# Latent attention on one core: 64 rows instead of 41 in the score matmuls

**Profiler page.** How to read it: one execution, slowest core, us unless ns; L and a number is a source line. 1 busy time by engine, 2 the same in 40 slices (tenths; PEclk the granted TensorE clock), 3 DMA queues, 4 the chain that set the end, 5 groups by cost and what they waited for, 6 DMA issues and landing times. The chain is left out here.

```text
span 5247.9 us, 143424 instructions
## 1 busy us (share of the span) xinstructions
PE 4961.6 (95%) x46348; PEld 3103.1 (59%) x46348; DVE 3839.2 (73%) x8399; ACT 3594.2 (68%) x10738; POOL 3597.6 (69%) x4498
## 2 busy tenths in 40 slices
PE   7999999999999997899999997999999999999998
PEld 4666666666666663344444443666666666666665
DVE  5888878888788882455555555888878888788885
ACT  4888888888888882133333332888878878788785
POOL 6988888888888882211111123988888888888884
PEclk8999999999999996598988898999999999999998
DMA  2122122221212211000000001122121221212211
GB/s 74 47 58 52 45 60 50 56 54 47 58 49 60 50 47 20 5 3 3 3 3 3 3 3 48 48 51 59 45 60 48 53 56 44 60 48 56 53 45 34
DMA packets 296849, 217.73 MB, mean 41 GB/s; under 512 B 82028, under 2 KB 293608, under 8 KB 295144
## 3 DMA queue, kind: packets, MB, share of 16 engines
q1 hardware_dynamic: 296072, 208.01, 15.8%
HBM read 40.83 MB, written 1.05 MB: 8 GB/s over the span
## 5 line engine op out<-in xcount | busy, mean ns | idle before, releaser
L541 POOL TENSOR_TENSOR inv<-ssm,neg_half 128x8 f32<-128x8 f32 x768 | 1364.3, 1776 | 119.8 <-DVE ssm L860 55.3
L555 POOL TENSOR_TENSOR rot<-t 128x256 f32<-128x256 f32 x1536 | 1124.6, 752 | 335.8 <-DVE t L849 267.2
L732 ACT ACTIVATE prob<-ps,nmx,inv 128x96 f32<-128x96 f32 x3072 | 1288.1, 434 | 55.7 <-DVE nmx L846 44.0
L628 PE MATMUL ps<-w_qkv,xs 128*128 128x512 f32 x1536 | 874.3, 652 | 59.1 <-issue 28.8
L1361 ACT ACTIVATE ptl<-ps_l 128x1024 f32<-128x1024 f32 (+1 forms) x288 | 281.2, 977 | 707.9 <-PE ps_l L1222 560.3
L835 DVE TENSOR_REDUCE mx<-ps 128x4 f32<-128x384 f32 x768 | 424.5, 553 | 385.6 <-PE ps L655 382.9
L732 ACT ACTIVATION_READ_ACCUMULATOR prob<-ps,nmx,inv 128x1 f32 x3072 | 632.1, 206 | 0.0
L725 ACT COPY vt<-ps 128x256 f32<-128x256 f32 x768 | 286.4, 373 | 470.3 <-PE ps L666 458.7
L819 DVE TENSOR_TENSOR t<-ps,tab_s 128x256 f32<-128x256 f32 x1536 | 573.1, 412 | 36.2 <-issue 28.4
L827 DVE TENSOR_TENSOR prob<-prob,rec 128x384 f32<-128x384 f32 x768 | 562.6, 732 | 26.4
L716 ACT ACTIVATE sq<-ps 128x512 f32<-128x512 f32 x768 | 472.9, 616 | 109.1 <-PE ps L628 107.4
(11 more groups left out here) (192 smaller groups left out, 8291.2 us busy)
## 6 DMA issues: line engine op xcount, KB each, us to landing
vs<-vt SPq DMA_DIRECT2D x768, 96.0 KB, 2.2
vs<-vt SPq DMA_DIRECT2D x768, 64.0 KB, 2.0
vs<-vt SPq DMA_DIRECT2D x768, 32.0 KB, 1.8
xs<-x_a SPq DMA_DIRECT2D x384, 32.0 KB, 1.9
w_qkv<-in_L_ffn_Wqkv SPq DMA_DIRECT2D x48, 256.0 KB, 3.8
w_qkv<-in_L_ffn_Wqkv SPq DMA_DIRECT2D x48, 128.0 KB, 3.1
w_o<-in_L_ffn_Wo SPq DMA_DIRECT2D x12, 512.0 KB, 4.1
w<-in_L_ffn_W SPq DMA_DIRECT2D x12, 341.0 KB
```

The costliest lines, as they stand in the source:

```text
L541: nc.gpsimd.tensor_tensor(inv[:, n % 4], ssm[:, n % 2], neg_half[:, 0:2 * HU], ALU.pow).then_inc(z["inv_ready"], 1)
L555: nc.gpsimd.tensor_tensor(rot[:, n % 4, half[w]], t1[:, n % 2, half[w]], t2[:, n % 2, half[w]], ALU.add).then_inc(z["rotated_" + w], 1)
L628: pe.matmul(ps[:, j % 2, :], xs[:, j // UT % 2, :], w_qkv[:, 0:2, u * 256:(u + 1) * 256], start=True, stop=True).then_inc(z["qk_ready"], 1)
L732: e = nc.scalar.activation(prob[:, n % 2, h, :], scores[:, h % 2, h // 2, :], ACT.Exp, scale=inv[:, n % 4, h:h + 1], bias=nmx[:, n % 2, h: ...
```

**Old kernel.**

| | us |
|---|---|
| median of 3 runs | 5265.4 |
| lowest and highest of them | 5253.43, 5268.99 |
| the profiled execution, its own time | 5250.07 |
| its span, first to last instruction | 5247.9 |
| mean granted clock over the span | 0.951 |

**Task.**

```python
x = x + 0.5 * ffn(layernorm(x))       # six layers of windowed attention and gated FFN
x = x + latent_attention(layernorm(x))
x = x + 0.5 * ffn(layernorm(x))       # the same six layers again
```

```python
q = concat([q_content, q_rope]); k = concat([k_content, k_rope])   # 8 + 32
scores = einsum('bhqd,bhkd->bhqk', q, k) / sqrt(40)
attn = softmax(where(causal, scores, -inf))
out = einsum('bhqk,bhkd->bhqd', attn, v) @ W_o                     # v: 8 per head
```

**Change tried.** The slice of a head's partitions that `scores` and `keyed` hand to the matmuls, as both stationary and moving operand, is 64 partitions in place of 41:

```diff
             def heads_rows(h):
-                return slice(64 * h, 64 * h + QS)
+                return slice(64 * h, 64 * h + 64)
```

**Forecast.** PE was taken as the bound, its time in latent attention hanging on the granted clock. Gains of 61 + 10 + 1 = 72 us from the median of 5265.4 gave 5193 us, with a range of 5144 to 5255 us.

**After the run.** Run time went down by 1.3%.

| | before | after |
|---|---|---|
| median of the runs, us | 5263.8 | 5190.8 |
| lowest and highest | 5253.4, 5269.0 | 5185.5, 5197.7 |
| span of the profiled execution, us | 5247.9 | 5185.8 |
| mean granted clock over the span | 0.951 | 0.968 |

The ratio of the times is 0.9872, with a 95% interval of 0.9849 to 0.9894: 73 us faster by the medians, 62.1 us by the two profiled spans. The forecast was 5193 us. The column before has one run more than the table ahead of the prediction.

The account below looks back on a forecast made before the run.

Parts of the forecast that it names:

- The mechanism: In latent attention, the granted clock follows how much of PE's array is in use: 128 of 128 rows, not 82.
- Nothing at a given clock: The four score lines' loads and matmuls take the same time with 64 rows as with 41: 0 us.
- The seven slow pairs: First seven pairs of the loop: low clock from 27.9 to 8 us each, 8.8 us saved per pair, 61 us in all.
- the exchange rate: Time lost per microsecond at 1.2 GHz in the loop: 0.46 from inside, 0.42 from outside, taken as 0.44.
- the rate from outside: Seven slow pairs against the last pair: 10.7 us of time for 25.6 us of low clock, 0.42.
- The last pair: The loop's eighth pair, with 2.3 us at 1.2 GHz: worth 1 us.
- The scores ahead of the loop: From 2138 to 2182 us, at a clock of 0.51: gain between 0 and 15 us, taken as 10.
- The rest, 0: The two stacks, untouched and at full clock but for short dips: 0 us.
- the offset of 15.3 us: The runs' median lay 15.3 us above the profiled execution; the forecast kept that, giving 5193 us beside 5178.
- By busy time, not by rows: Rival: PE's clock goes by busy time, or rows of zeros against ones don't count; no change, 5265 us, chance 0.14.
- Rows matter, but less: Rival: slow stretches shrink by a third or so, nothing gained at the stage's start; 5237 us, chance 0.18.
- A faster PE waits more and the clock falls more often: Rival: PE waits on DVE's maxima, two further falls of 14 us per pair; 5292 us, chance 0.05.

Follow-up runs that it names:

- both_zero: The kernel after, with the further 23 rows of each head holding zeros in both tiles: 5189.5 us, ratio to before 0.9863.
- both_one: The kernel after, with the further 23 rows of each head holding ones in both tiles: 5191.2 us, ratio to before 0.9868.
- rows33: The kernel after, with 33 rows for each head, leaving the 8 content rows out of both kinds of scores: 5462.9 us, ratio to before 1.0343.

**Why the prediction was right.**

**The mechanism** is shown. The granted clock follows the rows that PE's matmuls use: 33, 41, 42, 46, 52 and 64 rows for each head give 5463, 5264, 5248, 5211, 5191 and 5191 us, with the same instructions, the same order, and unchanged matmul durations at a given clock. That row count alone does it, and not the contents, is shown by both_zero and both_one. One reading that the prediction rested on was too plain: the 20 us of the first stack that it compared with hold not only matmuls of 128 rows but also L655's of 64 rows (16 records in 0.56 us at 69.08 us, and again at 73.21). The experiments don't need that comparison.

**Nothing at a given clock:** right, as the minimum and median of L1223 and the weight loads of 187 ns show.

**The seven slow pairs, 61 us:** 887.18 - 823.97 = 63.2 us measured. The size is right by luck, because two terms missed in opposite ways: 19.9 us of low clock at 0.44 was forecast for each pair, and it was 23.2 us at 0.39. The low clock left behind is 3.9 us a pair (27.1 us over the seven), not the 8 that I estimated. I had not seen that the pair ends inside a pass, with PE busy for 1.31 of 2 us, would stop being falls at all; the end of a pass, with PE quite idle, stayed one, as I said. And the exchange rate between the two loops is 64.2 us for 165.8 us of low clock, 0.39, not 0.44. What it left out is the 3.4 us that the end of a pass costs at any clock: I took the last pair, which has no such end, as the model for all. Three of the seven pairs end a pass, an estimated 1.5 us of the 10.7 us a pair that I put down to the clock; without them the rate from outside would have been 0.36.

**The last pair, 1 us:** 116.06 - 115.09 = 0.97.

**The scores ahead of the loop, 10 us:** from 2138 us to the loop's begin it was 52.07 us and is 43.41, so 8.7. Of these 1.1 us are no gain of the stretch: all of the stage begins that much earlier in this execution of after. From the first plain score (2139.34 us before, 2138.23 after) it went from 50.7 to 43.2 us, so 7.6, with 9 us still at 1.2 GHz.

**The rest, 0:** not quite. Up to the first plain score the traces differ by those 1.1 us. Behind the loop the kernel after takes 2065.33 us where before took 2054.59, so 10.7 us come back in this pair of executions. Windows from the loop's end to the first matmul of the second stack, before:
```profile
3193.31:3243.60 50.29, 25.12 (x73) 12.66 (x73) 14.70 (x26) 2.52 (x4) 11.47 (x7) 0.72 0.15 57
```
and after:
```profile
3120.47:3178.20 57.73, 32.97 (x72) 16.69 (x73) 14.90 (x26) 2.52 (x4) 11.47 (x7) 0.52 0.14 49
```
7.4 of the 10.7 us lie there: the same work with PE at a clock of 0.52 in place of 0.72. Nothing of the change touches this code. The profiled executions of the other kernels take 2055 to 2073 us behind the loop, so it varies from one to the next, and the one of before is the shortest of all fourteen; why, stays open. It is also as much as the profiles' 62.1 us fall short of the medians' 73. The parts that the change explains come to 63.2 + 1.0 + 7.6 = 71.8 us, as forecast. But the forecast for the profiled execution, 5178 us, was missed by 10 us (5187.95), and the one for the median, 5193, was met with the offset of 15.3 us kept: the median of after lies only 2.9 us above its profiled execution. That the two cancel is luck, and no trace shows where the time of the other executions lies.

**The rivals.** "By busy time, not by rows" is out: rows33 and both_zero refute its two halves. The rule of the Trainium skill that I had set beside it ("TensorE: Matmul & The Clock Gate", section "What's actually happening"), read as busy time, does not hold here: rows33's loop has PE busy for 1149.86 of 1205.69 us and a mean clock of 0.73, after's has it busy for a smaller share (855.51 of 939.06) and 0.99. "Rows matter, but less" had a third of the low clock go; 165.8 of 192.9 us went. Its 5237 us lies between the 5248 of 42 rows and the 5211 of 46. "A faster PE waits more and the clock falls more often": its first half is true, PE's idle time before the plain scores rose from 45.6 us to 53.1 us, and its second half is not.

Groups of PE in the kernel after, from 2138 to 3121 us:
```profile
L1191 PE MATMUL ps_l<-kT,qT 64*128 64x512 f32 (+3 forms) x1224 | 295.6, 566 | 53.1 <-DVE rpm L1446 31.6 <-DVE rpm L1451 8.4 <-DVE rpm L1448 6.5
```

**What to carry to other kernels.**

Where PE is the bound and the granted clock is low while PE is fully busy, look at the rows of the matmuls in that stretch. If the array's other rows are free and can hold zeros, wider slices cost no time at a given clock and gave 1.3% here; the same for the decode matmuls halved their stretch. Set a bound by comparing two stretches of the same work at different clocks, and check that the model stretch has all the fixed costs of the others (here, the end of a pass).

**What the runs showed of the hardware that I had not expected.**

- The dependence on rows is steep and then flat. One row for each head (41 to 42) already shows, 52 rows have the whole gain, and the last 12 (52 to 64) bring nothing that the times of the runs show, though the profiled loop is 5 us shorter (944.0 and 939.1 us); eight fewer (41 to 33) cost 3.4%.
- It is enough that half of the work has the rows: with either kind of scores left at 41, the loop is within 8 us of after's. The effect is not additive, since 73 us are there to be had and each half alone gives nearly all of them.
- The Trainium skill's page "TensorE: Matmul & The Clock Gate", section "Why this matters for your kernels", says that a matmul with few rows takes the same time as one with 128. For the instruction the traces agree: 589 ns with 33, 41 or 64 rows. For the kernel it is not the whole account, because the clock under all the instructions differs: 5463 us with 33 rows, 5191 with 64.
